# A Householder tridiagonalization step split anew between VectorE and ScalarE, with the norm's dot product on TensorE ahead of the others

**Trace summary.** The page is one execution under the profiler, slowest core; times in us unless marked ns, Lnnn a source line. Parts: engine busy times, 40 slices in busy tenths (PEclk is TensorE's granted clock), DMA queues, the critical chain, the costliest instruction groups (busy, mean ns, idle before and its releaser), DMA issues. The chain is left out here.

```text
span 2778.0 us, 40864 instructions
## 1 busy us (share of the span) xinstructions
PE 1777.5 (64%) x10702; PEld 1528.8 (55%) x10702; DVE 2056.6 (74%) x11488; ACT 698.2 (25%) x2432; POOL 255.7 (9%) x367
## 2 busy tenths in 40 slices
PE   6777787777777750000000504868998998999987
PEld 5777777666666640000000403657776877877776
DVE  6888888888888889998889996755535446355364
ACT  1111111111111121000000102544443443544434
POOL 0000000000000004232223200210001001010010
PEclk9999999999998875555555657889999999999999
DMA  0000000000000010000000000110000000000000
GB/s 27 1 1 1 1 1 1 2 1 1 1 1 1 1 35 17 0 0 1 1 1 0 1 1 23 53 46 8 16 0 15 15 0 15 0 15 15 0 8 8
DMA packets 23031, 23.33 MB, mean 8 GB/s; under 512 B 1585, under 2 KB 19665, under 8 KB 22737
## 3 DMA queue, kind: packets, MB, share of 16 engines
q1 hardware_dynamic: 20304, 13.15, 1.6%
q0 software_dynamic: 2560, 8.39, 0.9%
HBM read 13.15 MB, written 8.39 MB: 8 GB/s over the span
## 5 line engine op out<-in xcount | busy, mean ns | idle before, releaser
L272 PE MATMUL bank<-const 128*128 128x128 f32 x2134 | 373.3, 302 | 0.0
L272 PEld LDWEIGHTS bank<-const 128*128 128x128 f32 x2134 | 306.5, 208 | 0.3
L668 DVE SCALAR_TENSOR_TENSOR q<-rec,nb,q 128x14 f32<-128x14 f32 (+1 forms) x1270 | 276.4, 257 | 0.0
L664 DVE RECIPROCAL rec<-q 128x14 f32<-128x14 f32 (+1 forms) x1270 | 247.9, 237 | 13.3 <-DVE q L668 3.4
L1411 ACT ACTIVATE gate<-bank,gbias 128x128 f32<-128x128 f32 (+3 forms) x576 | 208.7, 433 | 180.7 <-PE bank L1366 134.0
L307 PE MATMUL bank<-zr,R 128*128 128x2 f32 x766 | 126.3, 258 | 179.6 <-DVE zr L401 98.4
L775 PE MATMUL bank<-tq,const 128*128 128x1 f32 x2 | 0.6, 364 | 368.0 <-DVEq L855 368.0
L307 PEld LDWEIGHTS bank<-zr,R 128*128 128x128 f32 x766 | 108.8, 195 | 222.6 <-DVE R L380 220.9
L775 PEld LDWEIGHTS bank<-tq,const 128*128 128x128 f32 x2 | 0.5, 314 | 368.1 <-DVEq L855 368.1
L299 PE MATMUL bank<-R,A 128*128 128x128 f32 x1278 | 192.5, 283 | 1.2 <-DVE A L449 0.4
L341 ACT ACTIVATE nrm<-nx 128x1 f32<-128x1 f32 x255 | 51.8, 203 | 526.4 <-DVE nx L383 526.4
(11 more groups left out here) (359 smaller groups left out, 4290.5 us busy)
## 6 DMA issues: line engine op xcount, KB each, us to landing
xnext<-in_x SPq DMA_DIRECT2D x16, 256.0 KB, 3.3
x_scratch<-x1out POOLq DMA_DIRECT2D x16, 256.0 KB, 3.7
xin<-x_scratch SPq DMA_DIRECT2D x16, 256.0 KB, 2.8
out<-yout POOLq DMA_DIRECT2D x16, 256.0 KB, 2.7
const<-in_consts SPq DMA_DIRECT2D x1, 1495.5 KB, 6.2
adjN<-in_adj SPq DMA_DIRECT2D x1, 256.0 KB, 6.5
wqkv<-in_L_gnn_Wqkv SPq DMA_DIRECT2D x1, 192.0 KB, 7.6
W<-in_L_gnn_W SPq DMA_DIRECT2D x2, 64.0 KB, 3.6
```

The lines of the kernel that those rows point to most:

```text
L272: mm(banks[7][:, 0, 0:P], ones, ident1, start=True, stop=True)
L664: inverse.append(ch.mark(v.reciprocal(rec[:, side, 0:points], q[:, row_of(side, i - 1), 0:points])))
L668: done[side] = ch.mark(v.scalar_tensor_tensor(q[:, r, 0:points], rec[:, side, 0:points], nb2[:, max(r, r + side):max(r, r + side) + 1], q[ ...
```

**Timings so far.**

| | before |
|---|---|
| time, median of 3 runs | 2785.13 us (2779.74 to 2790.08) |
| the profiled execution's own time | 2779.71 us |
| its span | 2778.0 us |
| step loop, by VectorE's copy of n2 (L383), x255 | first start 24.8 us, last 1013.8 us |
| 20 to 560 us: PE / VectorE / ScalarE busy, granted clock | 423.17 / 456.41 / 84.31 us, 0.99 |
| 560 to 1020 us: the same | 345.83 / 400.28 / 73.19 us, 0.90 |

**Computes.**

```python
def _L1_gnn_ref(features, A, W1, b1, W2, b2):
    deg = jnp.sum(A, axis=0) + jnp.sum(A, axis=1) - jnp.diagonal(A)
    d_inv_sqrt = jnp.where(deg > 0, jax.lax.rsqrt(deg), 0.0)
    L = jnp.diag(deg) - A
    L_norm = d_inv_sqrt[:, None] * L * d_inv_sqrt[None, :]
    _, U = jnp.linalg.eigh(L_norm)
    agg = jnp.einsum('mn,bnd->bmd', U.T, features)
    h = jax.nn.relu(agg @ W1 + b1)
    out = h @ W2 + b2
    return jnp.einsum('nm,bmd->bnd', U, out)
...
x = _layernorm(x + _L0_gnn_ref(x, adj, L0_gnn_Wqkv, L0_gnn_Wo), axis=-1)
x = _layernorm(x + _L1_gnn_ref(x, adj, L1_gnn_W1, L1_gnn_b1, L1_gnn_W2, L1_gnn_b2), axis=-1)
...
```

**Modification.** The copy of n2 and x0 to SBUF goes: ScalarE reads n2, and VectorE reads x0, from PSUM. TensorE computes x's products with R's first 128 columns (n2 among them) as a group of its own, with its own semaphore, and then the dots as before, in another bank. The half of nrm, the unit sign, tau, the mask times the inverse norm (minv), zx, Au and p move to ScalarE; the reciprocal of tau goes. The copy of u into V is made once for a panel. The warming calls go from (1 before and 2 after the sums; 3 and 2 with one tile) to (1 before the sums, 2 behind the heads product; 4 and 3 with one tile). Behind the loop, a few instructions on kept values rebuild tau's row.

```diff
--- before.py
+++ after.py
...
         PHASES = ((0, (0, 1)), (P, (1,)))
         BLOCKS = P // PANEL
         LAST = N - 1
+        WARM_EARLY, WARM_LATE = (1, 4), (2, 3)
         with nc.Block() as block:
...
+            n2 = banks[0][:, 0, XC:EC]
+            dots = banks[6][:, :, :]
             pZ = banks[1]
             pG = banks[2][:, 0, :]
             pPe, pPd, pDelta = banks[3], banks[4], banks[5]
@@ -283,12 +289,17 @@
                                 pe.wait_ge(h_p, k)
                                 heads = tiles if j == PANEL - 1 else tiles[0:1]
                                 for t in heads:
-                                    mm(dots[:, 1, P - w:P], R[:, t, EC:PC].broadcast_to([P, P]), R[:, t, PC:PC + w],
+                                    mm(dots[:, 1, PC - w:PC], R[:, t, EC:PC].broadcast_to([P, P]), R[:, t, PC:PC + w],
                                        start=(t == heads[0]), stop=(t == heads[-1]))
+                                keep_warm(WARM_LATE[lone])
 
                             pe.wait_ge(h_x, k + 1)
                             for t in tiles:
-                                last = mm(dots[:, 0, 0:P], R[:, t, XC:EC].broadcast_to([P, P]), R[:, t, w:PC + w],
+                                last = mm(banks[0][:, 0, 0:PC], R[:, t, XC:EC].broadcast_to([P, P]), R[:, t, 0:PC],
+                                          start=(t == tiles[0]), stop=(t == tiles[-1]))
+                            last.then_inc(h_n2, 1)
+                            for t in tiles:
+                                last = mm(dots[:, 0, 0:PC], R[:, t, XC:EC].broadcast_to([P, P]), R[:, t, w:PC + w],
                                           start=(t == tiles[0]), stop=(t == tiles[-1]))
                             last.then_inc(h_D, 1)
 
@@ -299,7 +310,7 @@
                                     last = mm(pZ[:, u, 0:PC], A[:, t, u * P:(u + 1) * P], R[:, t, 0:PC],
                                               start=(t == tiles[0]), stop=(t == tiles[-1]))
                             last.then_inc(h_z, 1)
-                            keep_warm(3 if lone else 1)
+                            keep_warm(WARM_EARLY[lone])
 
                             pe.wait_ge(h_u, k + 1)
                             pe.wait_ge(h_r, k + 1)
@@ -307,15 +318,15 @@
                                 last = mm(pG[:, 0:2], R[:, t, PC + w + 1:PC + w + 2].broadcast_to([P, P]), zr[:, t, :],
                                           start=(t == tiles[0]), stop=(t == tiles[-1]))
                             last.then_inc(h_g, 1)
-                            keep_warm(2)
 
                         done = blk * PANEL + first + len(steps_of(first, blk))
                         rows = 2 * len(steps_of(first, blk))
+                        keep_warm(1)
                         pe.wait_ge(h_p, done)
-                        pe.wait_ge(h_w, done)
-                        pe.wait_ge(h_pe, 2 * done)
                         for t in tiles:
                             nc.tensor.transpose(pPd[0:rows, 0, t * P:(t + 1) * P], R[:, t, PC:PC + rows], ident1)
+                        pe.wait_ge(h_w, done)
+                        pe.wait_ge(h_pe, done)
                         for t in tiles:
                             last = nc.tensor.transpose(pPe[0:rows, 0, t * P:(t + 1) * P], Pe[:, t, 0:rows], ident1)
                         last.then_inc(h_T, 1)
@@ -330,25 +341,56 @@
             def _(act):
                 A_ = nc.scalar.activation
                 A_(R[:, :, EC:PC], unit[:, :, 1:2], ACT.Copy).then_inc(h_e, 1)
+                A_(lift[:, :, :], unit[:, :, :], ACT.Copy, scale=LIFT).then_inc(h_V, 1)
+                act.wait_ge(h_V, 1)
                 for first, tiles in PHASES:
                     here = slice(tiles[0], T2)
+                    nt = len(tiles)
                     for blk in range(BLOCKS):
                         for j in steps_of(first, blk):
                             k = blk * PANEL + (first + j)
                             w = 2 * j
+                            p_col = R[:, here, PC + w:PC + w + 1]
                             u_col = R[:, here, PC + w + 1:PC + w + 2]
+                            tau, nbeta, inv = (kept[:, k, c:c + 1] for c in range(3))
+
                             act.wait_ge(h_n2, k + 1)
-                            A_(nrm[:, :], n2, ACT.Sqrt).then_inc(h_nrm, 1)
-
+                            A_(nrm2[:, :], n2, ACT.Sqrt, scale=4.0).then_inc(h_root, 1)
+                            act.wait_ge(h_sgn, k + 1)
+                            A_(unity[:, :], sgn[:, :], ACT.Copy, scale=2.0).then_inc(h_s1, 1)
+                            act.wait_ge(h_root, k + 1)
+                            A_(nrmh[:, :], nrm2[:, :], ACT.Copy, scale=0.25).then_inc(h_half, 1)
+
+                            act.wait_ge(h_inv, k + 1)
+                            A_(minv[:, here].unsqueeze(2), later[:, here, slice(k + 1, k + 2)], ACT.Copy, scale=inv).then_inc(h_m, 1)
+                            act.wait_ge(h_mag, k + 1)
+                            act.wait_ge(h_s1, k + 1)
+                            A_(tau, mag[:, :], ACT.Copy, scale=unity[:, :]).then_inc(h_tau, 1)
+                            act.wait_ge(h_m, k + 1)
+                            act.wait_ge(h_r, k + 1)
+                            for t in tiles:
+                                last = A_(zx[:, t:t + 1], zr[:, t, 0:1], ACT.Identity, scale=minv[:, t:t + 1],
+                                          bias=lift[:, t, slice(k + 2, k + 3)])
+                            last.then_inc(h_zx, 1)
                             act.wait_ge(h_u, k + 1)
                             A_(Pe[:, here, w:w + 1], u_col, ACT.Copy).then_inc(h_pe, 1)
+                            act.wait_ge(h_tau, k + 1)
+                            for t in tiles:
+                                last = A_(Au[:, t:t + 1], zr[:, t, 1:2], ACT.Identity, scale=tau, bias=zr[:, t, 0:1])
+                            last.then_inc(h_Au, 1)
                             act.wait_ge(h_z, k + 1)
-                            A_(R[:, here, EC:PC], unit[:, here, slice(k + 2, k + 2 + 1)], ACT.Copy).then_inc(h_e, 1)
-                            A_(V[:, here, slice(k, k + 1)], u_col, ACT.Copy).then_inc(h_pe, 1)
-
-                        rows = 2 * len(steps_of(first, blk))
+                            A_(R[:, here, EC:PC], unit[:, here, slice(k + 2, k + 3)], ACT.Copy).then_inc(h_e, 1)
+                            act.wait_ge(h_Au, k + 1)
+                            act.wait_ge(h_beta, k + 1)
+                            A_(p_col, Au[:, here].unsqueeze(2), ACT.Copy, scale=nbeta).then_inc(h_p, 1)
+
+                        n = len(steps_of(first, blk))
+                        rows = 2 * n
+                        k0 = blk * PANEL + first
                         act.wait_ge(h_T, blk + (first // PANEL + 1))
                         A_(PdT[0:rows, tiles[0] * P:N], pPd[0:rows, 0, tiles[0] * P:N], ACT.Copy).then_inc(h_Tc, 1)
+                        act.wait_ge(h_pe, k0 + n)
+                        A_(V[:, here, k0:k0 + n], Pe[:, here, 0:rows].rearrange("p t (j c) -> p t j c", c=2)[:, :, :, 0], ACT.Copy).then_inc(h_V, 1)
 
             @block.vector
             def _(dve):
@@ -371,28 +413,11 @@
                             w = 2 * j
                             x, e = R[:, here, XC], R[:, here, EC]
                             p, u = R[:, here, PC + w], R[:, here, PC + w + 1]
-                            z, r = zr[:, here, 0], zr[:, here, 1]
-                            tau, nbeta = kept[:, k, 0:1], kept[:, k, 1:2]
-                            below_h = later[:, here, slice(k + 1, k + 1 + 1)].rearrange("p t o -> p (t o)")
-                            next_e = unit[:, here, slice(k + 2, k + 2 + 1)].rearrange("p t o -> p (t o)")
-
-                            def scaled(dst, src, scalar, plus, op=ALU.add):
-                                return v.scalar_tensor_tensor(dst, src, scalar, plus, ALU.mult, op)
-
-                            dve.wait_ge(h_D, k + 1)
-                            v.tensor_copy(nx[:, :], dots[:, 0, XC - w:PC - w]).then_inc(h_n2, 1)
-                            if j:
-                                dve.wait_ge(h_pe, 2 * k)
-                                dve.wait_ge(h_w, k)
-                                i_E = ch.mark(v.tensor_tensor(Ec[:, here, :, 0:w], Pe[:, here, 0:w].unsqueeze(2).broadcast_to([P, nt, 2, w]),
-                                                              dots[:, 0:2, P - w:P].unsqueeze(1).broadcast_to([P, nt, 2, w]), ALU.mult))
-                            dve.wait_ge(h_n2, k + 1)
-                            i_sgn = ch.mark(v.tensor_scalar(sgn[:, :], x0, 0.0, 0.5, ALU.is_ge, ALU.subtract))
-                            if j:
-                                ch.reach(i_E)
-                                i_C = ch.mark(v.tensor_reduce(Cc[:, here, :], Ec[:, here, :, 0:w], AX.X, ALU.add))
-                            ch.reach(i_sgn)
```

(98 more changed lines are left out.)

**Estimate beforehand.** Each of the 255 steps was taken as one dependent chain with VectorE nearly always busy; +72 us in the first half, -9 in the second, -8 for steadier clock and shorter panel end gave +55, 2840 us, range 2785 to 2885.

**Outcome.** Run time went up by 10.8%.

The kernel takes 3088.76 us after the change (3084.05 to 3093.18, 4 runs) against 2787.61 us before (2779.74 to 2795.86, 4 runs): a ratio of 1.108, 95% interval 1.1042 to 1.1117. The profiled execution's own time is 3093.18 us, its span 3091.5 us.

The account below looks back on a forecast made before the run.

Parts of the forecast that it names:

- the path (p, heads product, warming calls, norm): First half, two tiles: p ends 1.07 us after zr, then 0.1 to TensorE, 0.22 heads, 0.49 warming; norm at 1.88, formerly 1.42.
- p's end behind zr: First half, ScalarE's queue behind zr: activations started 0.1 us apart, 0.2 us each, p ending 1.07 us after zr starts.
- 0.82: Second half, one tile: p ends 0.82 us after u; with heads and three warming calls, u to next norm 1.87 us, formerly 1.74.
- 4.25 us: First half, two tiles: step 4.25 us instead of 3.69, 128 x 0.56 = +72 us.
- The stretch from the norm's product to zr: First half: from the norm's matmul to zr 2.37 us, 2.27 before the change.
- 3.48: Second half, one tile: step 3.48 us instead of 3.55, about -9 us; missing copy and later zr win 0.2.
- The step that held: calls behind the wait: Warming calls now stand behind the heads product, which waits for p; second half, heads and three calls take 0.75 us.
- The way to the other side: Second half: early p hides heads and warming, x 0.65 us sooner a step; first half breaks even; about 2700 us; faster 0.18.
- a steadier clock in the second half: Second half: a steadier clock and a shorter panel end may together give 8 us more.

**Why the prediction was wrong.**

**Main cause.** Au and p, moved to ScalarE, stand last in its queue, behind two activations for zx and the copy of u. TensorE multiplies p in the heads product, so this product, the warming calls behind it and the next norm's product wait for p. In a step of the first half (two tiles) p ended 1.91 us behind the start of zr, against 1.07 us before the change; with Au and p put back on VectorE it ended 0.77 us behind it, and the kernel took 2842.93 instead of 3088.76 us: 246 of the 301 us lost. With zx alone put back on VectorE, so that Au and p stand further ahead in ScalarE's queue, p ended 1.19 us behind zr and the kernel took 2880.06 us. A little under half of the 246 us, about 113, came through TensorE's clock. The 55 us that remain are the place of the warming calls, less what the rest of the change gains.

**Forecast and outcome.** The prediction said 2840 us within 2785 to 2885, with a chance of 0.70 for slower by over 0.5%. The direction and the path (p, heads product, warming calls, norm) were right; the size was not: +301 us instead of +55.

**The term that failed first: p's end behind zr.** The prediction took 0.2 us for every activation and 0.1 us from one start to the next, from two plain copies in the trace before, and got 1.07 us, as long as p took on VectorE before; no activation in the loop before had a column of SBUF as its scale or bias. Measured were 1.91 us on two tiles, and on one tile 1.20 us behind u (952.15 + 0.29 - 951.24) where 0.82 was taken. Those 1.20 us are less than the 1.38 us before the change: on one tile p came no later than it had, and what makes the next norm late there is the warming calls behind the wait. The groups of the kernel after from 30 to 1250 us (count, then busy us and mean ns; a third field is the idle time before) show which activations differ:

```profile
L372 ACT ACTIVATE zx<-zr,lift,minv 128x1 f32<-128x1 f32 x363 | 125.0, 377 | 68.9 <-DVE zr L426 66.2 <-DVE zr L427 2.6
...
L379 ACT ACTIVATE Au<-zr,kept 128x1 f32<-128x1 f32 x362 | 122.7, 372 | 0.0
...
L385 ACT ACTIVATE R<-Au,kept 128x2 f32<-128x2 f32 x127 | 37.8, 297 | 0.0
...
L376 ACT ACTIVATE Pe<-R 128x2 f32<-128x2 f32 x127 | 24.1, 190 | 0.0
```

A copy takes 190 ns; one with a column of SBUF as its scale 297; one with columns as scale and bias 372 to 377 (these two are Identity, the others Copy; no run separates that from the operands), and the pair of zx held the queue for 0.57 us (303.21 to 303.78), not 0.2. The Trainium skill, page "ScalarE: Activation LUTs", section "What ACT_TABLE_LOAD costs", gives 186 ns, plus 0.833 ns for each element along the row, for an activation with immediate scale and bias, and about 93 ns more for each operand that is a column of 128 values. The trace agrees within 20 ns: 190, 297 and 372 ns.

The 0.84 us between 1.07 and 1.91 are nearly the whole error of the first-half step at full clock. Forecast were 4.25 us. Where four more warming calls filled TensorE's wait and the clock was 0.98, 5.18 us were measured on average (steps without a panel's end); another 0.09 is the base (3.78 us was the mean step before, not the 3.69 of the step read). The stretch from the norm's product to zr held: 2.37 us forecast, a median of 2.33 measured in that run. On one tile too the same term closes the sum: 3.48 + 0.38 = 3.86 us, measured 3.92.

**The term that was missing: the clock.** The prediction counted TensorE's passes at the rate of the step before, put the clock of the first half at nothing, and expected a steadier one in the second. A later p makes TensorE wait; the group of the heads product on the page after has it (behind the second bar: idle us before it, and what ended that, L385 being p):

```profile
L292 PE MATMUL bank<-R 128*128 128x2 f32 (+14 forms) x494 | 93.9, 269 | 210.4 <-ACT R L385 210.4
```

In the first half that was 130.0 us in 120 steps, about 1.08 us a step; the granted clock there was 0.77, and the eight weight loads of A's product took up to 1.83 us instead of 0.97, right in the chain from x to zr. With four more warming calls in the gap, and p as late as ever, the clock was 0.98 and the first half took 680.9 us instead of 793.9. So a wait on ScalarE was paid for twice: 113 us of the 301 are passes at 1.2 GHz, the lower of the clock's two levels.

**The step that held: calls behind the wait.** That the warming calls behind the heads product lie on the path was forecast, and the size too: put ahead of the wait for p, in the same number, they gave back 76.3 us in the second half (0.75 us a step were reckoned, 0.61 measured), and 125.0 us in the first, where the clock rose from 0.77 to 0.87 as well; the kernel took 2892.07 us.

**The way to the other side was real.** The prediction's case for faster was that p comes early enough to hide heads and warming in the second half while the first breaks even, about 2700 us. Not the change itself but the change with two edits, Au and p on VectorE and the warming calls ahead of the wait, came out there: 2714.59 us, the first half 518.2 us against 510.3 before the change, the second 405.4 against 478.7. The prediction had also put a steadier clock in the second half on the gaining side; there it was indeed 0.99 after 0.90 already in the kernel after the change.

The account of the loop's 307 us closes with these runs, in this order: 113.6 for the clock (1296.2 to 1182.6 us, gap filled), 130.8 for Au and p on ScalarE at full clock (to 1051.8, with them on VectorE and no filling), 128.2 for the warming calls behind the wait (to 923.6), less 65.4 which the rest of the change gains on the 989.0 before. How much of those 65.4 belongs to each of tau, minv, zx, the second product group, the two more warming calls on one tile and the steadier clock was not separated; about 11 us of them come at the panel ends of the second half.

**What to carry to other kernels.**

Before an instruction is moved from a busy engine to an idle one, look at who waits for its result and what will stand ahead of it in the new queue: ScalarE was the emptier engine here by busy time, and still slower to the one result that mattered. Cost each moved instruction by a row of the same engine with the same kind of operands, not by that engine's cheapest row. Calls that only keep TensorE's clock up belong ahead of the wait that they bridge: behind it they stood on the path here (0.61 us a step on one tile) and left the gap open.

**What the runs showed of the hardware.**

TensorE's idle time ahead of the heads product, 0.95 us in the step shown and about 1.08 us on average over the first half, went with a granted clock of 0.77, although TensorE's matmuls were busy for 636.95 of 796 us. Filling it with eight passes brought 0.98; with an idle time of 0.45 us in the step shown the clock was 0.97, with 0.28 us it was 0.99. Idle time alone does not tell the clock: the kernel before idled 0.77 us ahead of its sums in the first-half step shown, at 0.99, and the kernel after 0.69 us ahead of the heads product in the one-tile step shown, at 0.99 too.

The duration of an activation on 128 x 1 or 128 x 2 elements went with its operands and hardly with its size: 190 ns plain, 297 with one column as operand, and 372 with two although it was the smaller shape. In ScalarE's queue the next one started 0.10 us behind a plain copy and about 0.28 us behind one with two columns (303.78 to 303.88, and 303.21 to 303.78 for the two of zx).
